# Two-expert routing chosen by places among pairs of logits on VectorE, two batches at a time, one round earlier, and projections taken 512 columns at once

## The diff under test

It has four parts. VectorE adds the bias of a projection to 512 columns in one instruction where it took two of 256. The choice of experts is made by VectorE alone, for two batches (four row tiles) at once in every second round: it subtracts each logit from each of the other seven and itself, compares, and sums, which gives each expert's place; places 0 and 1 are chosen. Nine small instructions stand in steps 3 to 5, three in a step. The masks of GpSimd, and VectorE's maxima, fall away. The products `z*th` of the router (`mix`) go from VectorE to GpSimd, except for the last two batches. The logits are taken in step 1 and transposed in step 2 (before: steps 3 and 5), so that the slots of a batch are known in the fourth round behind it, and one round fewer follows the last batch; the rank product is done in every second round. The order of GpSimd's work in a round changes, too. The difference of the two chosen logits is formed once at the end instead of from stored maxima.

```diff
--- before.py
+++ after.py
@@ -41,12 +41,13 @@
 REST = slice(4, TT)
-LAST = 5
+LAST = 4
+LATE = B - 2
 START = 7
-M_SLOTS = ((("q23", 1),), (("k01", 1),), (("k23", 1),), (("logits", -3), ("v", 1)),
+M_SLOTS = ((("q23", 1),), (("logits", -3), ("v", 1)), (("k01", 1),), (("k23", 1),),
            (("y", -1), ("nh", 2)), (("u01", -2),), (("u23", -2),), (("q01", 2),))
-X_SLOTS = ((), (), (), (("turn", -2),), (("back", -2),), (("rows", -3),), (("t", -1),), (("rank", -4),))
+X_SLOTS = ((), (), (("rows", -3),), (("turn", -2),), (("back", -2),), (), (("t", -1),), (("rank", -3),))
 BY_ACT = ("y", "nh", "back")
@@ -57,7 +58,8 @@
         for p in range(PAIRS):
-            jobs = [(name, b + shift) for name, shift in slots[p] if 0 <= b + shift < B]
+            jobs = [(name, b + shift) for name, shift in slots[p]
+                    if 0 <= b + shift < B and (name != "rank" or (b + shift) % 2)]
             done[b, p] = full, dve, act
...
@@ -481,33 +482,10 @@
                 pool.tensor_tensor(n2[:], n2[:], rep(rstd2[:], 2, E), ALU.mult).then_inc(norm2_done, 1)
-            def keys(r, n):
-                pool.wait_ge(picked, 4 * r + 2 * n + 1)
-                v = (v1, v2)[n]
-                for k in range(2):
-                    i = pool.tensor_scalar(key[:, k, :], logit[:, k, :], v[:, 2 * r + k:2 * r + k + 1], None,
-                                           ALU.is_equal)
-                then(i)
-                pool.tensor_tensor(key[:], key[:], rep(order[:], 1, 2), ALU.mult).then_inc(keyed, 1)
-
-            def mask(r, n):
-                pool.wait_ge(picked, 4 * r + 2 * n + 2)
-                for k in range(2):
-                    i = pool.tensor_scalar(chosen[:, n, k, :], key[:, k, :], kmax[:, k:k + 1], None, ALU.is_equal)
-                return i
-
-            def knock_out(r):
-                past(pool, slotted, r)
-                then(mask(r, 0))
-                then(pool.tensor_scalar(both[:], chosen[:, 0, :, :], -3e38, None, ALU.mult))
-                pool.tensor_tensor(logit[:], both[:], logit[:], ALU.add).then_inc(keyed, 1)
-
-            def count(r):
-                then(mask(r, 1))
-                then(pool.tensor_tensor(both[:], chosen[:, 0, :, :], chosen[:, 1, :, :], ALU.add))
-                then(pool.tensor_tensor(earlier[:, 2 * r + 1, :], earlier[:, 2 * r, :], both[:, 0, :], ALU.add))
-                pool.tensor_tensor(earlier[:, 2 * r + 2, :], earlier[:, 2 * r + 1, :], both[:, 1, :], ALU.add)\
-                    .then_inc(keyed, 1)
+            def mix(r, half):
+                pool.wait_ge(squashed, 2 * r + half + 1)
+                at = slice(2 * half, 2 * half + 2)
+                pool.tensor_tensor(th[:, at, :], z[:, at, :], th[:, at, :], ALU.mult).then_inc(mix_done, 1)
             def fill_rows(r):
@@ -516,7 +494,7 @@
             def send(r):
-                pool.wait_ge(slotted, r + 1)
+                pool.wait_ge(slotted, r // 2 + 1)
                 pool.wait_ge(moved, r + 1)
@@ -528,26 +506,21 @@
                 live = b < B - 1
-                if 0 <= b - 4 < B:
-                    keys(b - 4, 0)
+                if 0 <= b - 3 < LATE:
+                    mix(b - 3, 1)
+                if 0 <= b - 1 < B:
+                    widen(b - 1)
                 if live:
                     stack(b + 1, (b + 1) % 2, 0)
-                if 0 <= b - 1 < B:
-                    widen(b - 1)
+                if 0 <= b - 2 < B:
+                    normalise_again(b - 2)
                 if live:
                     stack(b + 1, (b + 1) % 2, 1)
-                if 0 <= b - 4 < B:
-                    knock_out(b - 4)
-                if 0 <= b - 2 < B:
-                    normalise_again(b - 2)
-                if live:
-                    pool.wait_ge(m_dve, so_far(M_DONE, b, 1)[1])
-                    stack(b + 1, (b + 1) % 2, 2)
                 if b < B - 2:
@@ -555,19 +528,22 @@
                     normalise(b + 2)
-                if 0 <= b - 4 < B:
-                    keys(b - 4, 1)
                 if live:
                     pool.wait_ge(m_dve, so_far(M_DONE, b, 2)[1])
-                    stack(b + 1, (b + 1) % 2, 3)
-                if 0 <= b - 4 < B:
-                    count(b - 4)
+                    stack(b + 1, (b + 1) % 2, 2)
                 if 0 <= b - 5 < B:
                     send(b - 5)
+                if b == B + 3:
+                    send(B - 1)
+                if live:
+                    pool.wait_ge(m_dve, so_far(M_DONE, b, 3)[1])
+                    stack(b + 1, (b + 1) % 2, 3)
                 if b < B:
                     fill_rows(b - 2)
+                if 0 <= b - 2 < LATE:
+                    mix(b - 2, 0)
         @block.scalar
@@ -656,10 +632,8 @@
                         back(of)
-                if p == 7 and 0 <= b - 2 < B:
-                    squash(b - 2, 0)
-                elif p == 0 and 0 <= b - 3 < B:
-                    squash(b - 3, 1)
+                if p in (6, 7) and 0 <= b - 2 < B:
+                    squash(b - 2, p - 6)
             for b in range(B + LAST):
@@ -714,7 +688,10 @@
                 elif name == "logits":
-                    pe.wait_ge(mix_done, 2 * b + 2)
+                    if b < LATE:
+                        pe.wait_ge(mix_done, 2 * b + 2)
+                    else:
+                        pe.wait_ge(mix_late, 2 * (b - LATE) + 2)
                     for n, src in enumerate((z, th)):
@@ -740,15 +717,16 @@
                 elif name == "rows":
-                    pe.wait_ge(m_dve, so_far(M_DONE, r + 3, 3)[1])
+                    pe.wait_ge(m_dve, so_far(M_DONE, r + 3, 1)[1])
                     for k in range(2):
                 else:
-                    pe.wait_ge(keyed, 4 * r + 4)
-                    pe.matmul(spare[:, 0, 0:2 * EXP], lower[:], both[:].rearrange("p k e -> p (k e)"),
+                    m = r // 2
+                    pe.wait_ge(choice, 9 * m + 9)
+                    pe.matmul(spare[:, 0, 0:4 * EXP], lower[:], both[:].rearrange("p k e -> p (k e)"),
                               start=True, stop=False)
-                    mm = pe.matmul(spare[:, 0, 0:2 * EXP], ones[:],
-                                   earlier[:, 2 * r:2 * r + 2, :].rearrange("p k e -> p (k e)"),
+                    mm = pe.matmul(spare[:, 0, 0:4 * EXP], ones[:],
+                                   earlier[:, 4 * m:4 * m + 4, :].rearrange("p k e -> p (k e)"),
                                    start=False, stop=True)
@@ -812,7 +790,7 @@
                     else:
-                        pe.wait_ge(m_dve, so_far(M_DONE, b - 1, 3)[1])
+                        pe.wait_ge(m_dve, so_far(M_DONE, b - 1, 1)[1])
                 for k in range(JB):
@@ -951,10 +929,9 @@
                     past(dve, stack_done, 4 * (b - 1) + n + 1)
-                    for k in range(2):
-                        at = HG * (n // 2) + 2 * (n % 2) + k
-                        i = dve.tensor_scalar(xqk[:, n, k, :], bank[:, S * k:S * k + S], bqk[:, at:at + 1], None,
-                                              ALU.add)
+                    at = HG * (n // 2) + 2 * (n % 2)
+                    i = dve.tensor_tensor(xqk[:, n, :, :], bank[:].rearrange("p (k s) -> p k s", k=2),
+                                          rep(bqk[:, at:at + 2], 2, S), ALU.add)
                 return i
@@ -968,12 +945,14 @@
                 elif name == "rank":
-                    i = dve.tensor_tensor(slot_c[:], chosen[:],
-                                          rep(spare[:, 0, 0:2 * EXP].rearrange("p (k e) -> p k e", k=2), 1, 2),
+                    m = r // 2
+                    dve.wait_ge(choice, 9 * m + 9)
+                    i = dve.tensor_tensor(slot_c[:], chosen[:, :, 4 * m:4 * m + 4, :],
+                                          rep(spare[:, 0, 0:4 * EXP].rearrange("p (k e) -> p k e", k=4), 1, 2),
                                           ALU.mult)
                 else:
-                    past(dve, keyed, 4 * r - 1)
-                    i = dve.tensor_reduce(logit[:], spare.rearrange("p k (a e) -> p k e a", a=HK)[:, :, 0:EXP, :],
+                    i = dve.tensor_reduce(logit[:, 2 * r:2 * r + 2, :],
+                                          spare.rearrange("p k (a e) -> p k e a", a=HK)[:, :, 0:EXP, :],
                                           AX.X, ALU.add)
@@ -1050,17 +1029,37 @@
                 dve.tensor_scalar(rw2_s[:], rw2_s[:], 0.5, None, ALU.mult).then_inc(halved, 1)
+                dve.wait_ge(consts_done, 1)
+                dve.tensor_scalar(least[:], until[:], 0.0, 1.2e-38, ALU.is_le, ALU.mult)
+                dve.memset(places[:, 0:1], 0.0)
+                then(dve.memset(places[:, 1:2], 1.0))
             def mix(r, half):
                 at = slice(2 * half, 2 * half + 2)
-                dve.tensor_tensor(th[:, at, :], z[:, at, :], th[:, at, :], ALU.mult).then_inc(mix_done, 1)
-
-            def pick(r, n):
```

(98 more changed lines are left out.)

## The program it belongs to

```python
# 16 batches, 256 rows, 128 columns; 16 heads of 8; 8 experts of 512, the best 2 per row
h = _layernorm(x) * (1 + ca) + sa
x = x + ga * attention(h)            # 16 heads, scores + relative positions, softmax
h = _layernorm(x) * (1 + cb) + sb
logits = silu(h @ rw1 + rb1) @ rw2 + rb2          # 8 per row
k_logits, k_index = jax.lax.top_k(logits, 2)
k_prob = softmax(k_logits)
for e in range(8):
    we = jnp.sum(jnp.where(k_index == e, k_prob, 0.0), axis=-1)
    out = out + we[:, None] * (silu(h @ w1[e] + b1[e]) @ w2[e] + b2[e])
x = x + gb * out
```

## The kernel as it stood

| | |
|---|---|
| time, median of 3 | 813.03 us (810.63 to 813.3) |
| profiled execution: time, span | 810.99 us, 809.2 us |
| VectorE busy | 588.2 us, 73% |
| TensorE busy (products) | 608.3 us, 75% |
| ScalarE busy | 578.2 us, 71% |
| GpSimd busy | 505.2 us, 62% |
| DMA | 172.28 MB, mean 213 GB/s |

### Profiler output for the unedited kernel

One profiled execution on the slowest core, in us unless ns is written; L12 is line 12 of the kernel. 1 busy time (PEld: TensorE's weight loads), 2 busy tenths in 40 slices (PEclk: granted clock), 3 DMA queues, 4 the chain that ended last, 5 costly groups with the idle time before them and its releaser, 6 DMA issues. The chain is left out here.

```text
span 809.2 us, 18250 instructions
## 1 busy us (share of the span) xinstructions
PE 608.3 (75%) x4994; PEld 458.0 (57%) x4994; DVE 588.2 (73%) x2062; ACT 578.2 (71%) x1714; POOL 505.2 (62%) x789
## 2 busy tenths in 40 slices
PE   4578788878878888788888888855129999999330
PEld 3355455656556556565556555632118999989330
DVE  5988899889889899898898898642306666666227
ACT  2159899988888888888888888930018888888251
POOL 2654384585787887877877877567712555555504
PEclk9769999999999999999999999985559999999755
DMA  6889778868687787787777887510167888888083
GB/s 166 246 204 295 240 234 256 251 196 253 183 260 231 217 267 236 221 261 220 234 251 212 246 254 216 165 50 13 51 177 222 270 277 285 265 274 278 26 212 99
DMA packets 189434, 172.28 MB, mean 213 GB/s; under 512 B 18115, under 2 KB 175588, under 8 KB 189334
## 3 DMA queue, kind: packets, MB, share of 16 engines
q1 hardware_dynamic: 183494, 161.75, 66.1%
q0 software_dynamic: 4832, 8.44, 3.0%
q10 hardware_dynamic: 1008, 0.93, 0.4%
HBM read 97.94 MB, written 74.63 MB: 213 GB/s over the span
## 5 line engine op out<-in xcount | busy, mean ns | idle before, releaser
L605 ACT ACTIVATE P<-NS,nmax 128x256 f32<-128x256 f32 x512 | 254.3, 500 | 56.1 <-DVE nmax L1034 49.0
L1034 DVE CUSTOM_DVE_ANT_0 NS<-psS,bias 128x256 f32<-128x256 f32 x512 | 185.2, 416 | 0.9 <-PE psS L785 0.9
L985 DVE COPY stage<-psDist 128x768 f32<-128x768 f32 x125 | 118.3, 947 | 42.7 <-PE psDist L741 13.5
L803 PE MATMUL psT<-ident,P 128*128 128x128 f32 x1024 | 137.5, 277 | 8.7 <-ACT PT L616 7.9
L1293 POOL DMA_INDIRECT results_d<-y,row_u x87 | 86.1, 990 | 88.8 <-ACT y L1312 70.5
L616 ACT ACTIVATE PT<-psT 128x512 f32<-128x512 f32 x256 | 135.7, 581 | 0.1
L803 PEld LDWEIGHTS psT<-ident,P 128*128 128x128 f32 x1024 | 117.0, 143 | 29.5 <-issue 13.3
L785 PE MATMUL psS<-Kst,Qst 32*128 32x256 f32 x512 | 65.4, 334 | 50.4 <-DVE nmax L1034 50.3
L1410 DVE TENSOR_TENSOR FL<-F,FH 128x384 fp32r<-128x384 f32 x116 | 61.8, 554 | 52.5 <-ACT FH L1326 52.4
L605 ACT ACTIVATION_READ_ACCUMULATOR P<-NS,nmax 128x1 f32 x512 | 96.9, 189 | 0.0
L785 PEld LDWEIGHTS psS<-Kst,Qst 32*128 32x128 f32 x512 | 38.7, 187 | 78.0 <-DVE nmax L1034 70.0
(11 more groups left out here) (231 smaller groups left out, 1367.0 us busy)
## 6 DMA issues: line engine op xcount, KB each, us to landing
dist_d<-stage SPq DMA_DIRECT2D x128, 384.0 KB, 3.6
bias<-dist_d SPq DMA_DIRECT2D x256, 192.0 KB, 3.2
wUp<-pairs_d SPq DMA_DIRECT2D x29, 512.0 KB, 4.6
wDown<-pairs_d SPq DMA_DIRECT2D x29, 512.0 KB, 5.0
pairs_d<-pair SPq DMA_DIRECT2D x16, 512.0 KB, 3.2
x<-slots_d SPq DMA_DIRECT2D x29, 193.5 KB
raw<-in_L_ffn_w_dram SPq DMA_DIRECT2D x16, 256.0 KB, 4.0
y<-results_d SPq DMA_DIRECT2D x16, 256.0 KB, 4.9
```

The costliest lines, as they stand in the source:

```text
L605: act.activation(P[:, p % 2, h, q, :], NS[:, p % 2, h, q, :], ACT.Exp, scale=-1.0, bias=nmax[:, p % 2, k:k + 1], accum_out=lsum[:, b % 2, ...
L803: mm = pe.transpose(psT[:, h, S * k + 128 * q:S * k + 128 * q + 128], P[:, p % 2, h, q, 128 * k:128 * k + 128], ident[:])
L985: dve.tensor_copy(stage[:, p % STAGES, :, :, :], bank[:, :, 0:2 * RW].rearrange("p h (q c) -> p h q c", q=2)).then_inc(dist_out, 1)
L1034: dve.tensor_tensor_reduce(NS[:, p % 2, h, q, :], psS[:, h, S * q:S * q + S], bias[:, p, h, q, :], 1.0, 3e38, ALU.add, ALU.min, nmax[:, p ...
```

## A guess before measuring

VectorE and ScalarE were taken to share the limit in the first stage. From 813 us, 25 us in the rounds and 22 us behind the last batch were subtracted, experts untouched, giving 766 us, range 748 to 786.

## Timing with the edit

Change in run time: -4.2%.

The changed kernel takes 777.94 us (776.17 to 780.25, 4 runs) against 812.76 us for the kernel before on the same chip: a ratio of 0.958, 95% interval 0.955 to 0.961. That is 34.8 us less; forecast were 766 us and a range of 748 to 786. The profiled execution has a span of 775.4 us where the kernel before had 809.2.

The account below looks back on a forecast made before the run.

Parts of the forecast that it names:

- The reading that VectorE's own work limits the rounds: First stage: VectorE and ScalarE share the limit, so work taken from VectorE is felt until ScalarE fills up.
- That ScalarE and TensorE would hide such work: Rival in the follow-up with products back on VectorE: rounds stay at 29.3 and 30.1 us, time 776 to 780 us.
- That GpSimd would not become the limit: GpSimd, busy 80.42 us of 100, swaps small masks for two wide products and does not become the limit.
- The feared way to a slower kernel: Late mixes on GpSimd delay stacks, TensorE waits: 13 rounds grow 2 us each, about 824 us; chance of slower 0.05.
- The sum in the rounds: Routing rounds: net 3.5 us, less 0.6 exposed and for ScalarE's 15% idle, counted 1.9 us over 13 rounds, 25 us.
- Projections: VectorE, each round: four projections at two times 472 ns against about 681 ns for one instruction, 1.1 us saved.
- Products z*th: VectorE, each round: two mixes of 748 ns taken away, 1.5 us saved.
- The maxima: VectorE, each round: four maxima of 164 ns taken away, 0.6 us saved.
- The wait for GpSimd's keys: VectorE's wait for GpSimd's keys, 4.7 us in 100, goes: 1.5 us a round saved.
- The new choice: VectorE, for two batches: three added instructions of about 0.47 us and six of 0.16 us, 1.2 us a round.
- The transposes right behind the logits: Transposed logits follow directly on the logits taken, which exposes perhaps 0.6 us a round.
- The sum behind the last batch: Normalisation of batch 14 to last scatter, 55.5 us: without masks and with one round fewer, 22 us saved.

## Afterwards

### Why the prediction was right, and which of its terms were off

**The measured cause.** The kernel became 34.8 us faster for two reasons. VectorE is relieved in each of the fifteen rounds between the first and the last batch (a round is the attention of one batch, eight steps, with the routing of earlier batches beside it), which gives 19 us. And the choice of experts is no longer a ping-pong of small masks and maxima between GpSimd and VectorE, which gives 14 us behind the last batch. Kernels with only part of the change show where each part pays. "Rounds" is the time from the first to the last batch's reciprocal of row sums, "behind" is from that last one to the end of the last scatter, and the saving is worked out from the ratios to the kernel before:

| kernel | rounds, us | behind, us | time saved, us |
|---|---|---|---|
| before | 455.0 | 62.7 | 0 |
| with the new choice alone | 455.5 | 47.9 | 13.7 |
| and products z*th on GpSimd, projections 512 wide | 436.2 | 53.3 | 29.6 |
| and routing one round earlier (the whole change) | 435.9 | 48.3 | 34.3 |

So the 19 us of the rounds come with the products and the projections, the new choice gives nothing there and all its gain behind the last batch, and the earlier routing gives back the 5 us that the products on GpSimd cost there. The products are the larger part of the 19: with them alone put back on VectorE the rounds took 460 us for 436 and the kernel 803.9 us for 777.9, and with the projections alone in two halves again the rounds took 440 us. These two add up to more than 19. In part that is because the products put back beside the new schedule cost more than they did before the change, as said below; the rest of the difference is not explained by a run.

**Direction and range: right.** 766 us were forecast with a range of 748 to 786; 777.9 came. The reading that VectorE's own work limits the rounds holds for the products: with them back, VectorE's busy time in a round without a choice rose by 1.64 us, its idle time stayed at 4.00 us, and the round grew by just that. That ScalarE and TensorE would hide such work is refuted. That GpSimd would not become the limit held too: it was busy for 77.5 us of 100 after and 80.4 before. The feared way to a slower kernel, TensorE waiting for head stacks that come late from GpSimd, did not come: no such wait stands among TensorE's waits between 300 and 400 us.

**The sum in the rounds: 25 us forecast, 19 measured.** The gain of a round was nearly right, 1.9 us against 31.4 - 29.7 = 1.7, and the count was off: 13 rounds were taken, but only 10 ran at 31.4 us before, the others already at 28.3 to 29.6 us, or 24.5 for the last. That the 1.9 came out near is partly luck. Its terms added up to 2.9 us, mostly too much, and 1.0 us was taken off because ScalarE had only 15% idle, without a row that priced it; ScalarE did not fill up, and 9.3 of its 9.5 us of idle time in 100 still waited for VectorE's minima. The terms:

- Projections: 1.1 us a round were counted from mean durations, two times 472 ns against 681. Two such instructions overlap and hold VectorE 0.79 us, one of 512 columns 0.60, and much of the rest hides in waits. With the halves put back the rounds took 4 us more, 0.3 each.
- Products z*th: 1.5 us a round were counted from a mean duration of 748 ns. In the kernel before they held VectorE 1.34 us; put back beside the new schedule they cost 1.64 to 1.80, since the second of a round then took 1.27 us in place of 0.81, and 0.68 where GpSimd is not in its way. They stand behind VectorE's copy of the distances (`psDist` to `stage`), with which the waits of a step end, so nothing hides them, and the second one meets GpSimd's head stacks. The Trainium skill, page "SBUF — State Buffer", section "Who interferes with whom", says that a VectorE instruction with two SBUF inputs contends with a GpSimd instruction that reads SBUF, and that the order of issue decides which of the two is blocked. By that rule, the trace agrees: VectorE's product started at 351.43 us, while GpSimd's instruction was running, ended 0.54 us behind that one's end at 352.16, and GpSimd's next one took 1.59 us where it takes 1.27 alone.
- The maxima: 0.6 us a round were counted from four durations of 164 ns. Such a maximum holds VectorE 0.08 us where the next instruction follows at once (322.47 to 322.55 us), so the four are worth some 0.3 us.
- The wait for GpSimd's keys: 1.5 us a round were counted, from 4.7 us in a window of 100 that held four such waits. It is 1.19 us, once a round, and it did go.
- The new choice: 1.2 us a round were counted. VectorE's busy time is 1.74 us longer in every second round, 0.87 a round, and only 0.6 us of the 1.74 lengthens that round.
- The transposes right behind the logits: 0.6 us were counted. VectorE idles 1.24 us in step 2, where it idled not at all before: the copy of the distances waits for the transposed logits, and these wait for what VectorE takes over in the same step. With logits and transposes back in steps 3 and 5 a round without a choice was 0.7 us shorter, so the 0.6 was about right. In that kernel the choice stood in steps 0 to 2, a round with a choice was 0.7 us longer, and the rounds took 436 us just the same.

**The sum behind the last batch: 22 us forecast, 14.4 measured.** This is the term that was mis-sized. The prediction expected both the masks and a whole round to go. The masks went and gave all of it; the round fewer gave nothing of its own, since with the new choice alone and as many rounds as before the stretch was 47.9 us. The stretch is a chain of one batch. Measured from the timelines, before and after: last mark to context 4.2 and 5.4 us; to the sum with the attention's output 11.2 and 7.2; to the end of the second normalisation of batch 15 9.3 and 7.2; to its logits 15.0 and 12.2; from its logits to its slots 14.2 and 6.0; to the end of the last scatter 8.8 and 10.4. From the logits to the slots, where the choice is, it gave 8.2 us. The links ahead of that gave 7.7 together: before the change VectorE idled 4.13 us there for the transposes of batch 14, which wait for its normalisation, and this stood behind GpSimd's masks.

```profile
537.28 0.55 DVE L966 TENSOR_SCALAR h2T<-psDist,modT 128x256 f32<-128x256 f32 x1 [4.13 <-PE psDist L734]
```

After the change the start of that normalisation no longer decides. With the products of one more batch taken from GpSimd it came 2.3 us sooner behind the mark, and the last scatter ended within 0.02 us of where it did: GpSimd then waited for VectorE's statistics. The last link became 1.6 us longer: eight scatters of 1.27 us start only when the last pair has its slots, at 547.0 us, after GpSimd has stood idle for 7.75 us, where the first of the last eight went 1.1 us ahead of the last slots before. The earlier routing pays only together with the products on GpSimd. One round later with them there, sixteen scatters in a row start 33.1 us behind the mark and the stretch is 53.3 us; with them on VectorE the sixteen start at 27.7 us and it is 47.9, and with them on VectorE and the earlier routing it is 49.3.

**What decides the price of an instruction.** In a step VectorE has a gap between the row minima of the scores and the copy of the distances, 0.7 us in step 5 of a round without a choice, where nothing fills it. The four projections moved from ahead of that copy to behind it, with not one instruction added, made the kernel 49 us slower (827.4 us). The steady rounds grew by 2.6 to 2.9 us each. The four instructions hold VectorE 2.4 us of that; the rest goes with new waits of TensorE for its bank, though no run separates the two. The choice, in steps 3 to 5 with idle time of 0.36 to 0.7 us each, lengthens a round by 0.6 us for 1.74 us of work; in steps 0 to 2 it did so by 2.0 us, some 0.56 of it because its subtraction met a product on GpSimd.

**Left open.** No run tried the scatters of the last pair split in two, the projections and the products moved alone in the kernel before, or the old order of GpSimd's work with the new choice; so what is said of the choice holds for it together with that order. The rounds and the stretch behind are from one traced execution of each kernel. That the collision is one of SBUF ports is the explanation of the Trainium skill, page "SBUF — State Buffer", section "Who interferes with whom"; the runs show only that the two instructions ran one behind the other.

### What to carry to other kernels

Take the price of an instruction on the limiting engine from the start of the next one and not from its mean duration, and ask whether it stands ahead of a wait, where it may be free, or behind it, where all of it counts. Moving wide products of two SBUF tensors from VectorE to GpSimd paid in the rounds here though one took 1.27 us there for 0.68, since GpSimd had room in the rounds; behind the last batch, with the routing a round later, the same move cost 5 us. Count the rounds that really have the full load, and read the stretch behind the last round as the chain of one batch: with one round fewer and nothing else it need not become shorter.

### What the runs showed of the hardware

Two instructions of VectorE and GpSimd with two SBUF inputs each run one behind the other: with the products back on VectorE, the second one of a round, 128x512, took 1.21 to 1.28 us in place of 0.68 in 12 of 13 rounds (0.81 in the kernel before, where it began later within GpSimd's instruction); with the routing a round later, VectorE's subtraction of 128x256 took 983 ns in place of 422 beside GpSimd's product; and a GpSimd instruction of 1.27 us took 1.59 right behind VectorE's product. Two VectorE instructions of 256 columns from PSUM with 472 ns each hold the engine 0.79 us together; the reported durations of neighbours overlap by about 0.08 us.
